# Edges laid out on 128 partitions, stage boundaries of a record scatter moved, and SiLU as one ScalarE operation

**Profile.** One profiled execution on the slowest core, in us unless ns is written; L12 is line 12 of the kernel. 1 busy time (PEld: TensorE's weight loads), 2 busy tenths in 40 slices (PEclk: granted clock), 3 DMA queues, 4 the chain that ended last, 5 costly groups with the idle time before them and its releaser, 6 DMA issues. The chain is left out here.

```text
span 3132.9 us, 39882 instructions
## 1 busy us (share of the span) xinstructions
PE 2690.0 (86%) x12633; PEld 1404.4 (45%) x12633; DVE 1827.8 (58%) x2757; ACT 1400.8 (45%) x3271; POOL 1593.8 (51%) x1477
## 2 busy tenths in 40 slices
PE   1579999299999999999999997789999499999956
PEld 0443333144444444444444446643333246768633
DVE  6522233288888888888888884834444532134522
ACT  0102221177777778777777871012333201245310
POOL 5767788556767676666777640326775000000023
PEclk9689999599999999999999997999999799999968
DMA  3351112567777777777777754139997500000345
GB/s 91 83 128 23 31 23 43 159 225 243 239 250 231 255 236 245 234 246 244 241 246 238 245 163 158 32 136 360 322 319 280 145 0 1 1 1 1 130 147 168
DMA packets 195714, 514.34 MB, mean 164 GB/s; under 512 B 53543, under 2 KB 71317, under 8 KB 195609
## 3 DMA queue, kind: packets, MB, share of 16 engines
q0 software_dynamic: 116432, 334.82, 33.8%
q1 hardware_dynamic: 79177, 178.15, 16.7%
HBM read 544.06 MB, written 46.96 MB: 189 GB/s over the span
## 5 line engine op out<-in xcount | busy, mean ns | idle before, releaser
L810 POOL DMA_INDIRECT edge_at_d<-table_d,edge_ids x360 | 463.2, 1287 | 166.8 <-issue 91.8
L818 POOL DMA_INDIRECT edge_at_s<-table_s,edge_ids x360 | 366.7, 1019 | 223.9 <-ACT edge_scaled L989 127.8
L674 POOL DMA_INDIRECT records<-records_rec,records_slot x330 | 405.7, 1230 | 107.1 <-issue 97.2
L989 ACT ACTIVATE edge_scaled<-edge_at_s,edge_rec 128x256 f32<-128x256 f32 x1080 | 449.3, 501 | 0.0
L901 PE MATMUL edge_sums<-edge_msg,edge_spread 128*125 128x512 f32 x720 | 385.1, 617 | 15.8 <-DVE edge_msg L1115 7.2
L902 PE MATMUL edge_sums<-edge_scaled,edge_spread 128*125 128x384 f32 x720 | 292.6, 488 | 0.0
L2656 POOL MEMSET switch_none<- 16x128 f32 x1 | 0.2, 194 | 568.2 <-POOLq L1573 568.2
L1083 DVE TENSOR_TENSOR edge_ww<-edge_wb,edge_wa_sb 128x1024 f32<-128x1024 f32 x180 | 219.8, 1221 | 26.5 <-ACT edge_wa_sb L976 20.4
L838 PE MATMUL edge_turn<-k_ident,edge_at_s 128*128 128x128 f32 x1080 | 139.3, 280 | 89.9 <-DVE edge_at_s L1060 89.5
L902 PEld LDWEIGHTS edge_sums<-edge_scaled,edge_spread 128*125 128x125 f32 x720 | 135.9, 189 | 175.0 <-issue 175.0
L1060 DVE TENSOR_TENSOR edge_at_s<-edge_at_s,edge_at_d 128x1536 f32<-128x1536 f32 x90 | 158.3, 1759 | 94.0 <-DMA edge_at_s<-table_s,edge_ids 93.5
(11 more groups left out here) (424 smaller groups left out, 5245.2 us busy)
## 6 DMA issues: line engine op xcount, KB each, us to landing
experts_mat<-in_L_ffn_w_dram SPq DMA_DIRECT2D x54, 1024.0 KB, 8.6
ffn_mat<-in_L_ffn_w_dram SPq DMA_DIRECT2D x42, 1024.0 KB, 8.7
sw_switch<-in_L_ffn_expert_w_dram SPq DMA_DIRECT2D x16, 1024.0 KB, 10.0
edge_rec<-records SPq DMA_DIRECT2D x90, 80.0 KB
records_rec<-in_edges_dram POOLq DMA_DIRECT2D x10, 644.5 KB, 5.4
edge_at_d<-table_d,edge_ids POOLq DMA_INDIRECT x360
edge_at_s<-table_s,edge_ids POOLq DMA_INDIRECT x360
records<-records_rec,records_slot POOLq DMA_INDIRECT x330
```

The source lines that it names most:

```text
L674: pool.indirect_dma_start(out=self.records, out_offset=bass.IndirectOffsetOnAxis(ap=self.slot[:, n:n + 1], axis=0), in_=self.rec[:, b, f, ...
L810: pool.indirect_dma_start(out=at_d[:, rd, j, :], out_offset=None, in_=table_d, in_offset=bass.IndirectOffsetOnAxis(ap=ids[:, rr, j, 0:1], ...
L818: pool.indirect_dma_start(out=at_s[:, rs, j, :], out_offset=None, in_=table_s, in_offset=bass.IndirectOffsetOnAxis(ap=ids[:, rr, j, 1:2], ...
L989: done = act.activation(scaled[:, c % 2, j, m, :, :], units[:, 1 + m:5:3 - m, :], ACT.Copy, scale=rec[:, c % RINGR, j, 33 + m:34 + m])
```

**Starting point.**

| what | value |
|---|---|
| median time of 3 runs | 3124.34 us (3123.61 to 3125.48) |
| the profiled execution: its own time / span of its trace | 3134.79 us / 3132.9 us |
| TensorE busy | 2690.0 us (86% of the span) |
| VectorE busy | 1827.8 us (58%) |
| ScalarE busy | 1400.8 us (45%) |
| GpSimd busy | 1593.8 us (51%) |
| the 330 scatters of records on GpSimd | 405.7 us, 1230 ns each in the mean |

**Reference program.**

```python
# edge_index rows: edge_dst, edge_src; s0 = [pre(x)[edge_dst], ..., ip1]
g = jax.nn.silu(jnp.concatenate([x0, n1], -1) @ W_g1 + b_g1) @ W_g2 + b_g2
x = irrep_linear(merge_irreps(g[:, :MUL], x1 * g[:, MUL:, None]), W_nd0, b_nd0, W_nd1)
w = ssp(edge_attr @ W_f1) @ W_f2 * (ssp(s0 @ W_s1) @ W_s2)
...                                   # edge_feat from w, x[edge_src], edge_sh
out = jax.ops.segment_sum(edge_feat, edge_dst, num_segments=1250) + x
...                                   # softmax-free attention on the same nodes
scores = top_scores / (top_scores.sum(-1, keepdims=True) + 1e-20) * 2.5
shared = jax.nn.silu(xf @ sw1) * (xf @ sw3) @ sw2
return shared + routed                # routed: 64 experts, the best 2 of each node
```

**Modification.** Edges are laid out on 128 partitions instead of 125: 322 whole columns and one of 34 edges, so 323 indirect scatters instead of 330. The unused places of the last column get a row number beyond the table, and the scatter checks its bounds. The three boundaries move from 6, 30, 80 to 3, 14, 64. Of the ten node tiles' stores to DRAM, issued in five pairs, the last two pairs are issued in the mixer stage. In the edge stage the first six loads of records are issued ahead of the loads of weights, and the VectorE semaphores that they and the gathers wait for are raised at the start. SiLU of the nodes and of the shared expert becomes one ScalarE operation; the routing scores move behind the shared expert's products.

```diff
-EARLY, NODES_FROM, MIX_FROM = 6, 30, 80
+EARLY, NODES_FROM, MIX_FROM = 3, 14, 64
+STORED_EARLY = 6
+
+
+def store_node_rows(sp, t, acc, table_d, table_s, rows_d, nodes_saved):
+
+    two = slice(t, t + 2)
+    for part in PARTS:
+        sp.dma_start(tiles_of(table_d)[part, two, :], rows_d[part, two, :]).then_inc(nodes_saved, 16)
+        sp.dma_start(tiles_of(table_s)[part, two, 0:D], acc[part, two, :]).then_inc(nodes_saved, 16)
+        sp.dma_start(tiles_of(table_s)[part, two, D:D + 384], rows_d[part, two, 0:384]).then_inc(nodes_saved, 16)
...
                 load_mix(sp, mix, w)
-                for t in range(0, TILES, 2):
-                    two = slice(t, t + 2)
+                for t in range(0, STORED_EARLY, 2):
                     sp.wait_ge(kept, ROWS + 2 * (t + 2))
-                    for part in PARTS:
-                        sp.dma_start(tiles_of(table_d)[part, two, :], rows_d[part, two, :]).then_inc(nodes_saved, 16)
-                        sp.dma_start(tiles_of(table_s)[part, two, 0:D], acc[part, two, :]).then_inc(nodes_saved, 16)
-                        sp.dma_start(tiles_of(table_s)[part, two, D:D + 384], rows_d[part, two, 0:384]).then_inc(nodes_saved, 16)
+                    store_node_rows(sp, t, acc, table_d, table_s, rows_d, nodes_saved)
...
                         if h == 0:
-                            pe.wait_ge(drawn, c + 1)
+                            pe.wait_ge(kept, HIDDEN + CHUNKS + c + 1)
...
-                act.wait_ge(kept, GATE)
-                for c in range(CHUNKS):
-                    cols = slice(c * CH, (c + 1) * CH)
-                    act.activation(gate[:, :, cols], z[:, :, cols], ACT.Exp, scale=-1.0).then_inc(exped, 1)
+                act.wait_ge(kept, HIDDEN)
+                for h in range(2):
+                    for c in range(CHUNKS):
+                        j = HIDDEN + h * CHUNKS + c
+                        act.wait_ge(filled, j + 1)
+                        act.activation(z[:, h, c * CH:(c + 1) * CH], bank[:, j % 3, 0:CH], ACT.Silu,
+                                       bias=b_g1[:, h:h + 1]).then_inc(kept, 1)
...
-                for h in range(2):
-                    for c in range(CHUNKS):
-                        j = HIDDEN + h * CHUNKS + c
-                        dve.wait_ge(filled, j + 1)
-                        dve.tensor_scalar(z[:, h, c * CH:(c + 1) * CH], bank[:, j % 3, 0:CH], b_g1[:, h:h + 1], None,
-                                          ALU.add).then_inc(kept, 1)
-                for c in range(CHUNKS):
-                    g, zc = (a[:, :, c * CH:(c + 1) * CH] for a in (gate, z))
-                    dve.wait_ge(exped, c + 1)
-                    link(dve.tensor_scalar(g, g, 1.0, None, ALU.add))
-                    link(dve.reciprocal(g, g))
-                    dve.tensor_tensor(zc, zc, g, ALU.mult).then_inc(drawn, 1)
...
-EF = E // P
+EF, REST = E // 128, E % 128
+COLS = EF + 1
 GROUPS = (E + TILES * (GROUP - 1)) // GROUP
 REC = 40
-ECH, ECHUNKS = 33, EF // 33
+ECH = 33
+ECHUNKS = (COLS + ECH - 1) // ECH
...
+                sp.dma_start(ids[:, 0, 0:EF], src[0:128 * EF].rearrange("(p f) -> p f", f=EF)).then_inc(loaded, 16)
+                sp.dma_start(ids[:, 1, 0:EF], dst[0:128 * EF].rearrange("(p f) -> p f", f=EF)).then_inc(loaded, 16)
+                sp.wait_ge(cornered, 1)
+                for q, ends in enumerate((src, dst)):
+                    sp.dma_start(ids[0:REST, q, EF:COLS], ends[128 * EF:E].rearrange("(p f) -> p f", f=1)).then_inc(loaded, 16)
...
+                link(dve.tensor_scalar(beyond[:, :], block_n[:, EF:COLS], float(TILES), 2.0 ** 20, ALU.is_ge, ALU.mult))
...
+                link(dve.tensor_tensor(place[:, EF:COLS], place[:, EF:COLS], beyond[:, :], ALU.add))
...
-                ap=self.slot[:, n:n + 1], axis=0), in_=self.rec[:, b, f, :], in_offset=None
-                                    ).then_inc(self.scattered[b], 16)
+                ap=self.slot[:, n:n + 1], axis=0), in_=self.rec[:, b, f, :], in_offset=None,
+                bounds_check=GROUPS * GROUP - 1, oob_is_err=False).then_inc(self.scattered[b], 16)
...
+                def load(i, c):
+                    sp.wait_ge(scaled_set, i * BODY + (c + 1))
+                    sp.wait_ge(y_set, i * BODY + (c + 1))
+                    sp.dma_start(rec[:, c, :, :].rearrange("p j c -> p (j c)"),
+                                 records.rearrange("(g p j) c -> g p (j c)", p=128, j=G)[bass.ds(i * BODY + c, 1)]
+                                 .rearrange("g p c -> (g p) c")).then_inc(rec_in[c], 16)
+
+                for c in range(BODY):
+                    load(0, c)
                 sp.wait_ge(cleared, 1)
...
-                with sp.Fori(0, GROUPS // BODY) as i:
+                with sp.Fori(1, GROUPS // BODY) as i:
                     for c in range(BODY):
                         load(i, c)
...
+                dve.sem_inc(ww_set, 2)
+                dve.sem_inc(y_set, RINGR)
+                dve.sem_inc(prod_set, RINGD)
+                dve.sem_inc(sums_kept, 1)
                 dve.memset(from_drivers[:, :], 0.0).then_inc(cleared, 1)
...
+                for t in range(STORED_EARLY, TILES, 2):
+                    store_node_rows(sp, t, acc, table_d, table_s, rows_d, nodes_saved)
...
-                scatter.run(pool, MIX_FROM, EF)
+                scatter.run(pool, MIX_FROM, COLS)
...
-                act.preload_act_table_set(EXP_LN)
+                act.preload_act_table_set(SILU)
                 for n in range(len(jobs)):
                     act.wait_ge(filled, n + 1)
                     if n >= 2:
                         act.wait_ge(used, n - 1)
-                    act.activation(e[:, n % 2, :], pair[:, n % 2, 0:CH], ACT.Exp, scale=-1.0).then_inc(exped, 1)
-                    if n == 0:
-                        act.wait_ge(exp_asked, 1)
-                        act.activation(sig[:, :, :], best[:, :, 0:2], ACT.Exp, scale=-1.0).then_inc(sig_exped, 1)
+                    act.activation(e[:, n % 2, :], pair[:, n % 2, 0:CH], ACT.Silu).then_inc(curved, 1)
+                act.wait_ge(exp_asked, 1)
+                act.activation(sig[:, :, :], best[:, :, 0:2], ACT.Exp, scale=-1.0).then_inc(sig_exped, 1)
...
-                    dve.wait_ge(exped, n + 1)
-                    g, out = e[:, n % 2, :], hT[:, q, c * CH:(c + 1) * CH]
-                    link(dve.tensor_scalar(g, g, 1.0, None, ALU.add))
-                    link(dve.reciprocal(g, g))
-                    link(dve.tensor_tensor(out, pair[:, n % 2, 0:CH], g, ALU.mult))
-                    dve.tensor_tensor(out, pair[:, n % 2, CH:2 * CH], out, ALU.mult).then_inc(used, 1)
+                    dve.wait_ge(curved, n + 1)
+                    dve.tensor_tensor(hT[:, q, c * CH:(c + 1) * CH], pair[:, n % 2, CH:2 * CH], e[:, n % 2, :],
+                                      ALU.mult).then_inc(used, 1)
...
+                    if t == 3:
+                        scores()
```

More of the change, by code:

```diff
@@ L29 @@
 EXP_LN = "natural_log_exp_and_others"
+SILU = "silu_and_others"
 SOFT = ("padded", "edges_in", "scattered", "d_in", "s_in", "emptied", "x_in", "m_in", "o_in", "y_put", "fetched")
@@ L251, in stage_node_tables @@
         bank = s.ps("bank", [128, 3, 512])
-        chain, drawn, filled, kept, rooted, squared, exped = (
-            s.sem(n) for n in ("chain", "drawn", "filled", "kept", "rooted", "squared", "exped"))
+        chain, drawn, filled, kept, rooted, squared = (
+            s.sem(n) for n in ("chain", "drawn", "filled", "kept", "rooted", "squared"))
         HIDDEN, GATE, ROWS = CHUNKS, 3 * CHUNKS, 5 * CHUNKS
@@ L301, in _ @@
                         last.then_inc(filled, 1)
-                pe.wait_ge(drawn, CHUNKS + 1)
+                pe.wait_ge(drawn, 1)
                 for t in range(TILES):
@@ L401, in stage_edge_places @@
         s = Shop(nc, ctx, "places")
[L402 to L409, removed]
+        ids = s.sb("ids", [128, 2, COLS], I32)
+        d = s.sb("d", [128, COLS])
+        block_i = s.sb("block_i", [128, 2, COLS], I32)
+        block_n = s.sb("block_n", [128, COLS])
+        ones = s.sb("ones", [128, COLS])
+        inside = s.sb("inside", [128, TILES, COLS])
+        rank = s.sb("rank", [128, TILES, COLS])
+        totals = s.sb("totals", [128, TILES])
+        beyond = s.sb("beyond", [128, 1])
         small = s.sb("small", [128, 6, TILES])
         whole = s.sb("whole", [128, 2, TILES], I32)
-        place = s.sb("place", [P, EF])
+        place = s.sb("place", [128, COLS])
         pad = s.sb("pad", [128, FILL, REC])
@@ L420, in stage_edge_places @@
         fields, slot = scatter.fields, scatter.slot
-        loaded, masked, counted, summed, chain, listed, done, told = (
-            s.sem(n) for n in ("loaded", "masked", "counted", "summed", "chain", "listed", "done", "told"))
+        loaded, cornered, masked, counted, summed, chain, listed, done, told = (
```

(58 more changed lines are left out.)

**Predicted.** It took GpSimd's scatter chain to bound most stages up to the edges and VectorE to pace the shared expert. Savings of 17 + 11 + 20 = 48 us gave 3124 - 48 = 3076 us, range 3062 to 3096 us.

**Outcome.** Run time went down by 2.9%.

The changed kernel takes 3037.06 us (median of 4 runs, 3031.7 to 3041.77), the kernel before in the same comparison 3124.91 us (3123.61 to 3140.6). The ratio is 0.9707 with a 95% interval of 0.9671 to 0.9743: about 88 us faster by the medians, 80 to 103 us by the interval. The profiled execution took 3031.7 us, its span is 3029.8 us.

The account below looks back on a forecast made before the run.

Parts of the forecast that it names:

- seven scatters fewer: Stages up to the edge stage: GpSimd's chain loses seven scatters at 1.48 us each, 10 us.
- the only other price that it weighed was a higher one: Bounds-checked scatter of 128 rows takes 1.73 us: 323 x 0.25 = 81 us added, about 3157 us; slower given 0.04.
- GpSimd would still end the mixer: Mixer: gets nine more scatters but starts earlier by more than they take, so moved boundaries only shift scatters.
- 17 us on all of this: Up to the edge stage: 10 us from seven scatters fewer plus 7 us of GpSimd's idle time before the mixer.
- The 7 us put on the stores: Before the mixer: two of five store pairs moved into it remove most of GpSimd's 11.1 us idle, say 7 us.
- SiLU of the nodes, which the prediction called largely covered: Node stage: SiLU removes VectorE work that GpSimd's 50 scatters there largely cover; no separate saving counted.
- The start of the edge stage: Records loaded first and semaphores raised: the same 19 us of load and gathers begin at about 574 us, 11 us saved.
- The shared expert: VectorE paces TensorE; with one multiplication per job TensorE sets the pace, saving 17 us, with the end drain perhaps 20 us.

**Why the prediction fell short.**

**The main cause.** The change makes each of the scatters that write the edge records cheaper, which the prediction did not see: a scatter of 128 rows holds GpSimd 0.97 us and one of 125 rows 1.18 us. Over 323 scatters that is 323 x 0.21 = 68 us off the chain of GpSimd that ended most stages ahead of the edges. With the new layout alone, without the bounds check and with all else as before, the kernel took 3103.73 us against 3128.86 us and the edge stage started at 549.4 us instead of 574.0 us; no more of the 68 us showed there, mostly because the mixer was then ended by its arithmetic. With the bounds check alone it took 3136.6 us, scatters unchanged at 1.23 us in the mean. With everything but the layout it took 3095.09 us, 58 us more than the whole change. So it is the 128-row layout, not the check.

**The step that failed.** The prediction priced the layout as seven scatters fewer at 1.48 us each, 10 us; that is, it kept the old price of a scatter, and the only other price that it weighed was a higher one. The trace before had both prices, in its groups of GpSimd's other indirect DMAs (busy us, mean ns | idle before):

```profile
L818 POOL DMA_INDIRECT edge_at_s<-table_s,edge_ids x360 | 366.7, 1019 | 223.9 <-ACT edge_scaled L989 127.8 <-issue 96.1
...
L2034 POOL DMA_INDIRECT y_dram<-late_xT,ffn_token_rows x52 | 52.8, 1016 | 64.6 <-ACT late_xT L2142 48.8 <-issue 15.8
...
L1723 POOL DMA_INDIRECT tokens<-route_token,ffn_slots x20 | 26.2, 1308 | 46.0 <-DVE ffn_slots L1872 40.2 <-issue 5.8
...
L2666 POOL DMA_INDIRECT tokens<-switch_token,switch_put x10 | 12.0, 1197 | 10.8 <-issue 10.8
```

The first two move 128 rows each, the first (a gather) without a bounds check and the second (a scatter) with one. The last two are scatters of 125 rows with one number in each row, the first of them without a check and the second with one. A few long ones raise the means (one of the third group took 3.6 us); the median is 0.94 and 1.02 us for 128 rows, 1.18 and 1.19 us for 125. A further group is less plain: the 360 gathers of 128 rows by the edges' other end have a median of 1.16 us, though the first ones, with VectorE idle, took 0.95 to 1.01 us. The shortest of each group parts them cleanly: 0.94 to 0.97 us for 128 rows, 1.17 to 1.18 us for 125. So fewer and smaller rows cost more, with a check as without one, and the price of a scatter of 128 rows could have been read before the change was built.

**What followed from it.** The prediction held that GpSimd would still end the mixer, so that moved boundaries only shift scatters and the arithmetic of the nodes stays covered; it put 17 us on all of this. In fact GpSimd finished 21.9 us before VectorE, the mixer fell to its arithmetic, 373.1 us instead of 390.0, and what the stages ahead of it gave up reached its end. The 7 us put on the stores were right for GpSimd's idle time before the mixer, which fell from 11.1 to 4.5 us. The 62.2 us by which the edge stage starts earlier divide in this order: 24.6 us for the layout alone (574.0 to 549.4), 37.6 us more for the boundaries, the stores and the nodes' SiLU on top of it (549.4 to 511.9). Without the layout the same boundaries, stores and SiLU moved the start of the edge stage by 2.3 us, no more than such starts vary from trace to trace: what they freed went into the mixer, 420.1 us long and ended by GpSimd again. They are worth something only because the scatters became cheap. SiLU of the nodes, which the prediction called largely covered, is worth 5.8 us of stage length after the change: with the old arithmetic put back the node stage took 77.6 us instead of 71.8.

Without the layout the kernel gained 34 us (3128.86 to 3095.09 us), close to the 38 us that the prediction had on everything but its seven scatters: 7 for the stores, 11 for the start of the edge stage, 20 for the shared expert. That is luck. In that trace all that lies ahead of the edge stage came to 2.3 us, the start of that stage to 2.5 us and the shared expert to 30.0 us.

**The start of the edge stage: 11 us forecast, 2.3 us measured.** Loading the records first did bring the first cast of edge numbers on GpSimd forward by 12.0 us (1.8 us after the start of the stage instead of 13.8), but the cast then ran beside VectorE's two operations on the table of pairs and took 9.61 us instead of 0.19, which gave 9.4 us back. With these two operations moved later the cast took 0.19 us, so the collision is the cause; the time was not won, since VectorE then did that work, 8.9 us of it, just ahead of the first product. The Trainium skill, "SBUF — State Buffer", section "Who interferes with whom", says that VectorE and GpSimd share one pair of ports as an exclusive lock, which some VectorE operations take for their whole duration. For the second operation the traces agree: the cast ended at 523.24 us and that operation at 523.19 us, and where the two were moved later, another cast that began 0.15 us into the second alone took 3.52 us and ended with it. What held the cast beside the first operation is open: the cast had begun 0.84 us ahead of that operation, and gathers that GpSimd issued beside it where it was moved took 0.93 to 0.94 us, no longer than elsewhere.

**The shared expert: 20 us forecast, 29.3 us measured.** The mechanism was right: VectorE's chain of four operations paced TensorE, and one multiplication doesn't. The term was mis-sized. TensorE's idle time around the products fell from 17.8 + 4.8 to 0.3 + 1.0 us, 21.3 us, which is about what was counted; on top the products themselves went from 77.8 to 70.1 us busy (402 to 382 ns each), 7.7 us. Most of this second part is the clock, which the prediction left out: the median product took 373 ns in both traces, and the mean granted clock of the stretch rose from 0.93 to 0.97 of the upper of its two levels (1.2 and 2.4 GHz), which is about 5 us as an estimate (0.07 of 102.5 us less 0.03 of 73.2 us). Before, with TensorE pausing up to 3.3 us for VectorE, it was 0.91 to 0.92 in the mean from 1980 to 2045 us; after, without these pauses, it was 1.00 from 1890 to 1955 us. With the old chain put back the stretch took 102.4 us again, the products 408 ns each at a clock of 0.92, and the kernel 3062.47 us.

**What stays open.** Why 125 rows cost more than 128. Fewer rows as such are not it: the scatter of 32 rows that fills gaps in the table took 0.96 us after the change, as much as one of 128. Nor is it which edges share a scatter, which the layout changes too: the other DMAs of 125 rows above, which move no edges, cost 1.18 and 1.19 us as well. The Trainium skill, "DMA: Bandwidth & Descriptors", section "Why a DMA increments its semaphore by 16 and not by 1", says that a DMA is spread over the largest number of engines, at most 16, that divides the outermost dimensions of both its sides, with an exception for some direct copies issued from GpSimd. By that rule it would be 16 engines for 128 or 32 rows and, as an estimate, 5 for 125. The three measured prices fit that grouping, but no trace here shows the number of engines, no run varied the row count further, and the page states no cost on GpSimd for it.

**What to carry to other kernels.**

Price an indirect DMA by the row of the trace that has its number of rows, not by the row of the one being replaced; 125 and 128 rows were 20% apart here. When a change shortens the engine that ends a stage, work out which engine ends it next: boundaries and covered arithmetic that are worth 2 us while that engine ruled were worth 38 us once it did not. And when a load is brought forward, look at what its consumer will then run beside.

**What the runs showed of the hardware.**

The shortest indirect DMAs of 128 rows held GpSimd 0.94 to 0.97 us and the shortest of 125 rows 1.17 to 1.19 us, with a bounds check as without one.

The bounds check on 330 scatters of 125 rows cost no busy time on GpSimd (1234 against 1230 ns each), but in one trace of either kernel its idle time between them rose from 107.1 to 113.1 us, and the edge stage started 7 us later; the ratio of the times is 1.0017 (1.0001 to 1.0032).

A small GpSimd cast of 0.19 us took 9.61 us beside two VectorE operations of 5.27 and 3.55 us, and 3.52 us beside the second alone, while gathers issued beside the first of them took 0.93 to 0.94 us, as elsewhere.
